# Local attention on one Trainium2 core: scores and values as 64x32 tiles of TensorE instead of 128x32 tiles over block-diagonal operands

## The chip, the cores and the metric

The kernel runs on one core of one Trainium2 chip. The metric is the device time of one execution in microseconds. The kernel before takes 6526.33 us, the median of 3 runs (6523.06 to 6526.98). All arithmetic that the change touches is in float32, but for the mask, which is added in bfloat16.

## What is computed

Four blocks follow each other on an activation of 2048 tokens by 128 channels: a recurrent block, a stack of local attention and feed-forward (six layers), full attention, and the same stack again. The code below is shortened and the names of the blocks are mine.

```python
# L0_ffn: a six-layer stack of windowed attention and a gated feed-forward block, used twice
def local_attention(q, k, v):          # 16 heads of 64, window w = 32
    bq, bk, bv = (t.reshape(b, h, nw, w, d) for t in (q, k, v))
    bk2, bv2 = look(bk), look(bv)      # the window before and the window itself: 64 keys
    sim = jnp.einsum('bhwie,bhwje->bhwij', bq, bk2) * QK_SCALE
    sim = jnp.where(mask, -jnp.finfo(sim.dtype).max, sim)
    attn = jax.nn.softmax(sim, -1)
    out = jnp.einsum('bhwij,bhwje->bhwie', attn, bv2)
    return out.reshape(b, h, n, d)

for i in range(DEPTH):                 # DEPTH = 6
    x = attn_layer(shift_tokens(x), Wqkv[i], q_scale[i], k_scale[i], Wo[i]) + x
    x = ffn_layer(shift_tokens(x), ln_g[i], ln_b[i], W1[i], b1[i], W2[i], b2[i]) + x
...
x = x + recurrent_block(layernorm(x))  # 2048 tokens of 128 channels
x = x + local_stack(layernorm(x))
x = x + full_attention(layernorm(x))   # 16 heads of 64
x = x + local_stack(layernorm(x))      # the same weights again
```

In the local attention each of the 16 heads scores a window of 32 queries against 64 keys, those of the window before and its own.

## The kernel before

The tokens lie in 16 tiles of 128. A **turn** of a stack handles a group of four tiles (GT) through one layer: attention on each tile, then the feed-forward block on the group. Six layers of four groups make 24 turns in each of the two stacks, 48 in all. Each engine has its own program, written out by hand, with semaphores between them (`Signal.wait`, line 52, whose register arithmetic shows as line 56); `tensor_turn`, `scalar_turn`, `vector_turn` and `gpsimd_turn` are the bodies of the loops.

For one tile the work is this. TensorE projects the tile to q, k and v (`project`, line 758, 128x512 matmuls). ScalarE squares q and k (948), VectorE multiplies them by the rotary tables (`products`, 1116) and sums the squares (1122), GpSimd adds the halves (1275, 1276) and takes the inverse root (1284), VectorE multiplies by it (1128). TensorE transposes q and k by pairs of heads (770), ScalarE copies them to `qT` and `kT` (962, 973). A pair of heads then fills the 128 partitions: head 0 of the pair on partitions 0 to 63, head 1 on 64 to 127.

`scores` (line 773) adds the mask with one 128x512 matmul for each half of the heads (782) and then does, for each pair of heads and each of the four windows, one matmul (786): 32 stationary columns (the window's queries), 128 contraction rows (both heads of the pair), and 128 moving columns, which are 64 keys for each of the two heads. So that the two heads don't mix, `kT` is block-diagonal: for head 0 the rows of head 1 are zero, and the other way round. The four windows write to the four groups of 32 output partitions. A tile has 8 pairs x 4 windows = 32 such matmuls. VectorE takes the maximum (1134) and subtracts it (1137), ScalarE the exponential (980), VectorE the sum (1142). TensorE transposes the probabilities (800), and `attend` (line 803) multiplies them by the values in the same manner (812), with `vbd`, a block-diagonal copy of the values that SyncE makes by DMA (`copy_values`, 677). VectorE divides by the sums (`divide`, 1150), TensorE transposes the context (825) and projects it (833), VectorE adds it to the residual (1179), and the same operation frees the bank that TensorE's next transposes need.

The zeros are written once per stack: `vbd` by GpSimd (1239, 1240), `kT` by VectorE (1073), with the semaphore `zeroed` behind them. `previous_keys` on GpSimd (1291) copies the last window of one tile's `kT` in front of the next tile's. The last quarter of a turn is the feed-forward block: transposes (879), statistics (1204 to 1214), transposes (885), 128x512 matmuls (894, 895), gelu, and the output matmuls (901). The order on TensorE within one tile of `tensor_turn` is:

```python
transpose_probabilities(pe, turn, j - 1)
project(pe, projected, n, "k")
transpose_qk(pe, turn, j, 1)
attend(pe, turn, j - 1)
project(pe, projected, n, "v")
transpose_context(pe, turn, j - 1)
scores(pe, turn, j)
project_out(pe, turn, j - 1)
```

Of the float32 matmuls each stands as two records in the trace, each with its own weight load: 32 matmuls are 64 records.

## Time and profile before

| | |
|---|---|
| median of 3 runs | 6526.33 us (6523.06 to 6526.98) |
| span of the profiled execution | 6521.8 us |
| time around the span, median less span | 4.5 us |
| TensorE matmul busy | 5578.1 us, 86% |
| VectorE busy | 5012.8 us, 77% |
| ScalarE busy | 3769.5 us, 58% |
| GpSimd busy | 3423.8 us, 52% |
| mean granted TensorE clock | 0.944 |
| first stack, full attention, second stack begin | from about 140, 2410 and 4386 us on |

The page gives no own time of the profiled execution besides its span, so the median stands beside it. The page's parts are read in this order: the busy shares and the 40 slices say which engine is full in which stage; the costliest groups say on what; the waits and the chain of work say which of it sets the end. A busy TensorE is not a TensorE at its peak, since the ends of matmuls are modelled.

### The profile page before, as it was taken

To read this page: it belongs to the slowest core of one execution; us is meant where nothing else is said; L and a number is where in the kernel's file an instruction comes from. 1 tells how busy PE (TensorE), PEld (TensorE's weight loads), DVE (VectorE), ACT (ScalarE), POOL (GpSimd) and SP (SyncE) were. 2 spreads that over 40 slices of the span, in tenths; PEclk is the share of its full clock that TensorE was granted. 3 is DMA by queue.
4 is the path that set the end of the run, shared out by engine and by line. 5 is a ranking of instruction groups with operands and counts; after the bars stand their busy time and mean duration, and the time that the engine had idled before them with its cause. 6 is when DMAs were issued, how large, how long until landed. Compare 5 with 4: busy or idle time off the path is not lost. (4 is left out here: it accounts for less than half of the span.)

```text
span 6521.8 us, 142043 instructions
## 1 busy us (share of the span) xinstructions
PE 5578.1 (86%) x49788; PEld 3877.4 (59%) x49788; DVE 5012.8 (77%) x6239; ACT 3769.5 (58%) x6856; POOL 3423.8 (52%) x2170
## 2 busy tenths in 40 slices
PE   3688888888888868998998999986888888888888
PEld 1455555555555546777777777764555555555555
DVE  4677777777777776887887888886778877778777
ACT  2455545554455536777777777763555555555554
POOL 1667667766666752210210211125777777777777
PEclk7899999999999989999999999998999999999999
DMA  1122121212212120000000000001221222121212
GB/s 37 46 51 65 45 60 50 65 50 56 51 49 67 49 52 2 2 3 2 3 3 1 3 3 1 1 18 55 51 68 45 67 51 65 48 68 49 64 51 61
DMA packets 184952, 257.28 MB, mean 39 GB/s; under 512 B 54984, under 2 KB 79940, under 8 KB 182468
## 3 DMA queue, kind: packets, MB, share of 16 engines
q1 hardware_dynamic: 184516, 251.14, 14.9%
q8 instruction: 313, 5.13, 0.4%
q14 instruction: 123, 1.01, 0.1%
HBM read 44.44 MB, written 1.05 MB: 7 GB/s over the span
## 5 line engine op out<-in xcount | busy, mean ns | idle before, releaser
L1116 DVE TENSOR_TENSOR f_prod<-ps,f_tab 128x2048 f32<-128x2048 f32 x394 | 901.4, 2288 | 459.7 <-ACT f_sq L948 448.5
L758 PE MATMUL ps<-f_wqkv,f_xs 128*128 128x512 f32 x2360 | 1186.8, 627 | 61.5 <-issue 38.1
L1284 POOL TENSOR_TENSOR f_stat<-f_stat,minus_half 128x16 f32<-128x16 f32 x394 | 1154.2, 2929 | 32.8
L1275 POOL TENSOR_TENSOR f_qk<-f_prod 128x512 f32<-128x512 f32 x394 | 504.0, 1279 | 764.5 <-DVE f_prod L1116 592.2
L1128 DVE TENSOR_TENSOR f_qk<-f_qk,f_stat 128x1024 f32<-128x1024 f32 x392 | 706.9, 1813 | 190.0 <-POOL f_stat L1284 188.5
L1765 DVE TENSOR_REDUCE b_mx<-ps 128x1 f32<-128x512 f32 x1028 | 685.6, 688 | 200.0 <-PE ps L1494 193.8
L1641 ACT ACTIVATE b_p_hi<-ps 128x512 fp32r<-128x512 f32 x1024 | 614.3, 600 | 285.0 <-PE ps L1502 273.1
L1760 DVE TENSOR_TENSOR b_p_lo<-ps,b_p_hi 128x512 fp32r<-128x512 f32 x1024 | 684.7, 683 | 53.1 <-ACT b_p_hi L1641 50.5
L1844 POOL TENSOR_TENSOR b_both<-b_qkv 128x1024 f32<-128x1024 f32 x36 | 68.2, 1894 | 1243.5 <-ACT b_qkv L1626 1243.5
L1502 PE MATMUL ps<-ident,b_pr 128*128 128x128 f32 x4096 | 639.0, 279 | 86.2 <-DVE b_p_lo L1760 64.8
L948 ACT ACTIVATE f_sq<-ps 128x1024 f32<-128x1024 f32 x394 | 404.0, 1025 | 521.8 <-PE ps L758 521.8
L1658 ACT ACTIVATE b_pr<-ps,b_nm 128x512 f32<-128x512 f32 x1024 | 699.7, 689 | 0.1
L758 PEld LDWEIGHTS ps<-f_wqkv,f_xs 128*128 128x128 f32 x2360 | 419.1, 198 | 420.1 <-issue 415.3
L1502 PEld LDWEIGHTS ps<-ident,b_pr 128*128 128x128 f32 x4096 | 473.4, 141 | 304.0 <-DVE b_p_lo L1760 255.7
L1276 POOL TENSOR_TENSOR f_qk<-f_prod 128x512 f32<-128x512 f32 x394 | 645.5, 1638 | 0.0
L1514 PE MATMUL ps<-b_p_hi,b_v 128*128 128x256 f32 x2048 | 568.2, 309 | 1.4
L980 ACT ACTIVATE f_pr<-f_pr 128x1024 f32<-128x1024 f32 x194 | 205.1, 1057 | 599.6 <-DVE f_pr L1137 598.2
L770 PE MATMUL ps<-ident,f_qk 128*128 128x128 f32 x3120 | 442.7, 278 | 113.3 <-DVE f_hT L1179 55.2
L770 PEld LDWEIGHTS ps<-ident,f_qk 128*128 128x128 f32 x3120 | 359.2, 142 | 272.7 <-issue 145.2
L1514 PE MATMUL ps<-b_p_lo,b_v 128*128 128x256 f32 x2048 | 511.5, 282 | 0.0
L1493 PE MATMUL ps<-b_k_hi,b_q 128*128 128x512 f32 x1028 | 476.5, 463 | 28.7 <-ACT b_pr L1658 27.7
L973 ACT ACTIVATE f_kT<-ps 64x512 f32<-64x512 f32 x776 | 457.9, 590 | 32.1 <-PE ps L770 22.8
(195 smaller groups left out, 11252.0 us busy)
## 6 DMA issues: line engine op xcount, KB each, us to landing
f_vbd<-f_vtok SPq DMA_DIRECT2D x1176, 128.0 KB, 2.3
f_vbd<-f_vtok SPq DMA_DIRECT2D x784, 64.0 KB, 2.0
f_wqkv<-in_Wqkv SPq DMA_DIRECT2D x14, 1536.0 KB, 8.1
f_wo<-in_Wo SPq DMA_DIRECT2D x12, 512.0 KB, 4.0
f_tabs<-in_tabs SPq DMA_DIRECT2D x2, 2048.0 KB
f_w<-in_W SPq DMA_DIRECT2D x12, 341.0 KB, 3.0
f_w<-in_W SPq DMA_DIRECT2D x24, 64.0 KB
b_w<-in_b_Wkv SPq DMA_DIRECT2D x18, 64.0 KB, 2.0
```

Of the source, the lines that this page charges most:

```text
L758: last = pe.matmul(dst[:, 512 * half:512 * half + 512], xs[:, j * P:(j + 1) * P], w, start=True, stop=True)
L770: last = pe.transpose(narrow_bank(use)[:, c * P:(c + 1) * P], src, ident[:])
L1116: v.tensor_tensor(prod[u][:], src.unsqueeze(2).broadcast_to([P, H, 2, DH]), tab[j % 2][:, u].unsqueeze(1).broadcast_to([P, H, 2, DH]), ALU ...
L1128: v.tensor_tensor(buf[:], buf[:], stat[:, j % 2, u, :].unsqueeze(2).broadcast_to([P, H, DH]), ALU.mult).then_inc(normed.sem, 1)
L1276: pool.tensor_tensor(dst[:, :, half:], src[:, :, 0, half:], src[:, :, 1, 0:half], ALU.add) \
L1284: pool.tensor_tensor(st, st, minus_half[:, 0:H], ALU.pow).then_inc(rinv.sem, 1)
L1502: last = pe.transpose(ps[:, PT_BANK + b % 2, k * P:(k + 1) * P], pr[i % 2][:, (KB * b + k) * P:(KB * b + k + 1) * P], ident[:])
L1514: last = pe.matmul(ps[:, C_BANK, 0:QG * P], v2[:, t, h2].rearrange("p r c -> p (r c)"), part[:, t].rearrange("p a b -> p (a b)"), start=(t ...
L1641: act.activation(p_hi[g % 2][:, KB * b:KB * b + KB, i % QG, :], ps[:, PT_BANK + b % 2, :].rearrange("p (a c) -> p a c", c=P), ACT.Copy) \
L1658: act.activation(pr[i % 2][:, 512 * b:512 * b + 512], ps[:, b, :], ACT.Exp, bias=nm[:, i % 2:i % 2 + 1], accum_out=rs[:, i // QG % 4, i % ...
L1760: v.tensor_tensor(p_lo[g % 2][where], ps[:, PT_BANK + b % 2, :].rearrange("p (a c) -> p a c", c=P), p_hi[g % 2][where].bitcast(F32), ALU.s ...
L1765: v.tensor_reduce(mx[:, i % 2, b:b + 1], ps[:, b, :], axis=AX.X, op=ALU.max).then_inc(bank_max.sem, 1)
```

## The change

`scores` and `attend` now use 64 contraction rows instead of 128. For each pair of heads and each window there are two matmuls, one for each head, on the row half where that head lies, with 64 moving columns instead of 128. The products with zeros are gone, and `kT` and `vbd` have half their size. The two row halves write to different banks: head 0 of every pair to the first bank of the wide slot, head 1 to the second. The two mask matmuls now stand together ahead of all the score matmuls. VectorE's `softmax` reads the scores in the new order and writes `pr` in the old one; `divide` does the same for the context. ScalarE's copy of `kT` is one 128-partition instruction for each half of the heads instead of two of 64 partitions, `previous_keys` copies half as much, the two memsets of `vbd` are gone and those of `kT` are half as long. A `settle`, an increment of a semaphore that nobody waits for, stands twice in each `attend`. The DMAs of `copy_values` keep their number and sizes.

```diff
--- before.py
+++ after.py
@@ -514,9 +514,9 @@
         stat = sb("stat", [P, 2, 2, H])
         qk = [[sb(f"qk{i}{u}", [P, H, DH]) for u in range(2)] for i in range(2)]
         qT = sb("qT", [P, HP, P])
-        kT = [sb(f"kT{i}", [P, HP, 2, WIN + P]) for i in range(2)]
+        kT = [sb(f"kT{i}", [P, HP, WIN + P]) for i in range(2)]
         vtok = [sb(f"vtok{i}", [P, 2, 512]) for i in range(2)]
-        vbd = [sb(f"vbd{i}", [P, NW, 2, 512]) for i in range(2)]
+        vbd = [sb(f"vbd{i}", [P, NW, 512]) for i in range(2)]
         pr = [sb(f"pr{i}", [P, H, 2 * WIN]) for i in range(2)]
         mx = sb("mx", [P, H])
         rs = [sb(f"rs{i}", [P, H]) for i in range(2)]
@@ -685,10 +685,10 @@
         for h2 in range(2):
             lo = DH * h2
 
-            sp.dma_start(vbd[a][lo:lo + WIN, 0, h2, :], vtok[b][P - WIN:P, h2, :]).then_inc(v_keys[a], 16)
-            sp.dma_start(vbd[a][lo + WIN:lo + DH, 0, h2, :], vtok[a][0:WIN, h2, :]).then_inc(v_keys[a], 16)
+            sp.dma_start(vbd[a][lo:lo + WIN, 0, :], vtok[b][P - WIN:P, h2, :]).then_inc(v_keys[a], 16)
+            sp.dma_start(vbd[a][lo + WIN:lo + DH, 0, :], vtok[a][0:WIN, h2, :]).then_inc(v_keys[a], 16)
             for w in range(1, NW):
-                sp.dma_start(vbd[a][lo:lo + DH, w, h2, :], vtok[a][WIN * (w - 1):WIN * (w + 1), h2, :]) \
+                sp.dma_start(vbd[a][lo:lo + DH, w, :], vtok[a][WIN * (w - 1):WIN * (w + 1), h2, :]) \
                     .then_inc(v_keys[a], 16)
 
     def v_keys_wait(eng, turn, j):
@@ -776,16 +776,17 @@
         dst = wide_slot(("s", j))
         qkT_sb.wait(pe, turn, 4 * j + 3)
         k_prev.wait(pe, turn, j)
-        for half in range(2):
-            bank = dst[:, 512 * half:512 * half + 512]
+        for h2 in range(2):
             mask = first_mask if j == 0 else masks[:, 1, :]
-            pe.matmul(bank, identb[:], mask, start=True, stop=False, skip_group_check=True)
-            for c in range(4):
-                hp = 4 * half + c
-                for w in range(NW):
-                    last = pe.matmul(bank[WIN * w:WIN * (w + 1), c * P:(c + 1) * P],
-                                     qT[:, hp, WIN * w:WIN * (w + 1)],
-                                     kT[j % 2][:, hp, :, WIN * w:WIN * (w + 2)],
+            pe.matmul(dst[:, 512 * h2:512 * h2 + 512], identb[:], mask, start=True, stop=False,
+                      skip_group_check=True)
+        for hp in range(HP):
+            for w in range(NW):
+                for h2 in range(2):
+                    rows = slice(DH * h2, DH * h2 + DH)
+                    last = pe.matmul(dst[WIN * w:WIN * (w + 1), 512 * h2 + DH * hp:512 * h2 + DH * (hp + 1)],
+                                     qT[rows, hp, WIN * w:WIN * (w + 1)],
+                                     kT[j % 2][rows, hp, WIN * w:WIN * (w + 2)],
                                      start=False, stop=True, skip_group_check=True)
         last.then_inc(s_ps.sem, 1)
 
@@ -808,11 +809,14 @@
         for hp in range(HP):
             if hp % 4 == 0:
                 pT_sb.wait(pe, turn, 2 * j + hp // 4)
+                settle(pe)
             for w in range(NW):
-                last = pe.matmul(dst[WIN * w:WIN * (w + 1), hp * P:(hp + 1) * P],
-                                 pT[:, hp, WIN * w:WIN * (w + 1)],
-                                 vbd[j % 2][:, w, :, hp * DH:(hp + 1) * DH],
-                                 start=True, stop=True)
+                for h2 in range(2):
+                    rows = slice(DH * h2, DH * h2 + DH)
+                    last = pe.matmul(dst[WIN * w:WIN * (w + 1), 512 * h2 + DH * hp:512 * h2 + DH * (hp + 1)],
+                                     pT[rows, hp, WIN * w:WIN * (w + 1)],
+                                     vbd[j % 2][rows, w, hp * DH:(hp + 1) * DH],
+                                     start=True, stop=True)
         last.then_inc(ctx_ps.sem, 1)
 
     def transpose_context(pe, turn, j):
@@ -968,12 +972,9 @@
             k_prev.wait(act, turn, j - 1)
             for half in range(2):
                 qkT_ps.wait(act, turn, 4 * j + 2 + half)
-                for h2 in range(2):
-                    rows = slice(DH * h2, DH * h2 + DH)
-                    last = act.activation(
-                        kT[j % 2][rows, 4 * half:4 * half + 4, h2, WIN:],
-                        narrow_bank(("kT", 2 * j + half)).rearrange("p (a b) -> p a b", b=P)[rows], ACT.Copy)
-                last.then_inc(qkT_sb.sem, 1)
+                act.activation(kT[j % 2][:, 4 * half:4 * half + 4, WIN:],
+                               narrow_bank(("kT", 2 * j + half)).rearrange("p (a b) -> p a b", b=P),
+                               ACT.Copy).then_inc(qkT_sb.sem, 1)
 
         def exponentials(turn, j):
             shifted.wait(act, turn, j)
@@ -1130,11 +1131,15 @@
 
         def softmax(turn, j):
             src = wide_slot(("s", j)).rearrange("p (h c) -> p h c", c=2 * WIN)
+            by_parity = "p (a two) c -> p two a c"
             s_ps.wait(v, turn, j)
             v.tensor_reduce(mx[:], src, axis=AX.X, op=ALU.max).then_inc(maxed.sem, 1)
             maxed.wait(v, turn, j)
             pT_ps.wait(v, turn, 2 * j - 3)
-            v.tensor_tensor(pr[j % 2][:], src, mx[:].unsqueeze(2).broadcast_to([P, H, 2 * WIN]),
+            v.tensor_tensor(pr[j % 2][:].rearrange(by_parity, two=2),
+                            src.rearrange("p (two a) c -> p two a c", two=2),
+                            mx[:].rearrange("p (two a) -> p two a", two=2).unsqueeze(3)
+                            .broadcast_to([P, 2, HP, 2 * WIN]),
                             ALU.subtract).then_inc(shifted.sem, 1)
 
         def sum_up(turn, j):
@@ -1147,9 +1152,10 @@
             ctx_ps.wait(v, turn, j)
             cT_ps.wait(v, turn, 2 * j - 1)
             inverted.wait(v, turn, j)
-            v.tensor_tensor(cn[:].rearrange("p (h c) -> p h c", c=DH),
-                            wide_slot(("ctx", j)).rearrange("p (h c) -> p h c", c=DH),
-                            rs[j % 2][:].unsqueeze(2).broadcast_to([P, H, DH]), ALU.mult) \
+            v.tensor_tensor(cn[:].rearrange("p (a two c) -> p two a c", two=2, c=DH),
+                            wide_slot(("ctx", j)).rearrange("p (two a c) -> p two a c", two=2, c=DH),
+                            rs[j % 2][:].rearrange("p (a two) -> p two a", two=2).unsqueeze(3)
+                            .broadcast_to([P, 2, HP, DH]), ALU.mult) \
                 .then_inc(ctx_sb.sem, 1)
 
         return products, norms, normalise, softmax, sum_up, divide
@@ -1236,10 +1242,8 @@
         for s in (tab_sb, clamped, rinv, rotated, k_prev, rstd_a, rstd_sb):
             s.start(pool, nth)
         pool.wait_ge(x_ready, 1)
-        pool.memset(vbd[0][:], 0.0)
-        pool.memset(vbd[1][:], 0.0).then_inc(zeroed, 1)
         layernorm_gpsimd(pool, var0, rstd0, small, minus_half, nth + 1)
-        pool.wait_ge(zeroed, 2 * nth + 2)
+        pool.wait_ge(zeroed, nth + 1)
         pool.wait_ge(consts, 16 * N_CONSTS * (nth + 1))
         pool.wait_ge(h0, 4 * nth + 4)
         tables(pool, base, 0, 0, 0)
@@ -1288,7 +1292,7 @@
         qkT_sb.wait(pool, turn, 4 * j - 1)
         s_ps.wait(pool, turn, j - 2)
         settle(pool)
-        pool.tensor_scalar(kT[j % 2][:, :, :, 0:WIN], kT[1 - j % 2][:, :, :, P:P + WIN], decay[:, 0:1],
+        pool.tensor_scalar(kT[j % 2][:, :, 0:WIN], kT[1 - j % 2][:, :, P:P + WIN], decay[:, 0:1],
                            None, ALU.mult).then_inc(k_prev.sem, 1)
 
     def gpsimd_turn(pool, turn, layer, g):
```

The `zeroed` waits count `nth + 1` instead of `2 * nth + 2` on all engines.

TensorE, the body of the turn, one tile (values by 812 or 816, scores by 786 or 787). Before:

```order
L812 MATMUL ps<-f_vbd,f_pT 32x128 x32
L56 ISA
L758 MATMUL ps<-f_wqkv,f_xs 128x512 x2
L56 REGISTER_ALU
L825 MATMUL ps<-ident,f_cn 128x128 x4
L56 REGISTER_ALU
L825 MATMUL ps<-ident,f_cn 128x128 x4
L56 REGISTER_ALU
L782 MATMUL ps<-f_masks,identb 128x512
L786 MATMUL ps<-f_kT,f_qT 32x128 x16
L782 MATMUL ps<-f_masks,identb 128x512
L786 MATMUL ps<-f_kT,f_qT 32x128 x16
```

The same place in the changed kernel:

```order
L816 MATMUL ps<-f_vbd,f_pT 32x64 x64
L56 ISA
L758 MATMUL ps<-f_wqkv,f_xs 128x512 x2
L56 REGISTER_ALU
L829 MATMUL ps<-ident,f_cn 128x128 x4
L56 REGISTER_ALU
L829 MATMUL ps<-ident,f_cn 128x128 x4
L56 REGISTER_ALU
L781 MATMUL ps<-f_masks,identb 128x512 x2
L787 MATMUL ps<-f_kT,f_qT 32x64 x64
```

Nothing else changes place on TensorE: the second mask moves ahead of the first half of the scores, and the small matmuls double in number and halve in moving columns.

ScalarE, between the squares of q or k (948, now 952) and the copy of the values (955, now 959); `f_kT` is the copy of the transposed keys. Before:

```order
L948 ACTIVATE f_sq<-ps 128x1024
L56 REGISTER_ALU
L56 ISA
L973 ACTIVATE f_kT<-ps 64x4x128 x2
L56 REGISTER_ALU
L973 ACTIVATE f_kT<-ps 64x4x128 x2
```

The same place in the changed kernel:

```order
L952 ACTIVATE f_sq<-ps 128x1024
L56 REGISTER_ALU
L56 ISA
L975 ACTIVATE f_kT<-ps 128x4x128
L56 REGISTER_ALU
L975 ACTIVATE f_kT<-ps 128x4x128
```

Two instructions of twice the partitions stand where four stood; the order is the same.

## Rows read from the trace of the kernel before

**Rows 1.** Page, part 1: busy time of each engine, share of the span, instructions.

```profile
PE 5578.1 (86%) x49788; PEld 3877.4 (59%) x49788; DVE 5012.8 (77%) x6239; ACT 3769.5 (58%) x6856; POOL 3423.8 (52%) x2170
```

**Rows 2.** Windows: a turn in each stack; busy us (records) by engine, PEclk, DMA share, GB/s.

```profile
1679.00:1770.00 91.00, 76.72 (x786) 50.48 (x786) 66.90 (x64) 45.54 (x68) 62.24 (x42) 0.92 0.19 49
5240.40:5324.40 84.00, 73.73 (x788) 48.00 (x787) 67.01 (x64) 45.67 (x69) 62.35 (x42) 0.98 0.19 50
```

**Rows 3.** Timeline, PE, one turn: start us, us, engine, line, operation, count [idle before <-releaser].

```profile
5251.29 0.38 PE L782 MATMUL ps<-f_masks,identb 128*128 128x512 bf16 x1
5251.60 1.08 PE L786 MATMUL ps<-f_kT,f_qT 128*32 128x128 f32 x32
...
5253.94 2.05 PE L833 MATMUL ps<-f_cT,f_wo 128*128 128x128 f32 x16
...
5262.59 1.95 PE L812 MATMUL ps<-f_vbd,f_pT 128*32 128x128 f32 x64
5264.47 1.98 PE L758 MATMUL ps<-f_wqkv,f_xs 128*128 128x512 f32 x4
5267.24 1.09 PE L825 MATMUL ps<-ident,f_cn 128*128 128x128 f32 x8 [0.79 <-DVE f_cn L1150]
...
5285.48 1.09 PE L825 MATMUL ps<-ident,f_cn 128*128 128x128 f32 x8 [1.99 <-DVE f_cn L1150]
...
5301.45 1.09 PE L825 MATMUL ps<-ident,f_cn 128*128 128x128 f32 x8 [0.51 <-DVE f_cn L1150]
...
5308.53 0.66 PE L879 MATMUL ps<-ident,f_xf 128*128 128x128 f32 x4
...
5334.45 1.09 PE L825 MATMUL ps<-ident,f_cn 128*128 128x128 f32 x8
```

**Rows 4.** Timeline, DVE, the same turn.

```profile
5254.08 1.23 DVE L1134 TENSOR_REDUCE f_mx<-ps 128x16 f32<-128x1024 f32 x1 [1.22 <-PE ps L786]
...
5260.36 2.29 DVE L1116 TENSOR_TENSOR f_prod<-ps,f_tab 128x2048 f32<-128x2048 f32 x1 [1.03 <-ACT f_sq L948]
...
5265.90 1.22 DVE L1150 TENSOR_TENSOR f_cn<-ps,f_rs 128x1024 f32<-128x1024 f32 x1
...
5275.35 1.67 DVE L1128 TENSOR_TENSOR f_qk<-f_qk,f_stat 128x1024 f32<-128x1024 f32 x1 [1.72 <-POOL f_stat L1284]
...
5333.11 1.21 DVE L1150 TENSOR_TENSOR f_cn<-ps,f_rs 128x1024 f32<-128x1024 f32 x1
```

**Rows 5.** Timeline, POOL, the same turn.

```profile
5262.82 1.29 POOL L1275 TENSOR_TENSOR f_qk<-f_prod 128x512 f32<-128x512 f32 x1 [3.54 <-PE ps L770]
...
5272.32 2.93 POOL L1284 TENSOR_TENSOR f_stat<-f_stat,minus_half 128x16 f32<-128x16 f32 x1
```

**Rows 6.** Timeline, ACT, the same turn.

```profile
5262.82 2.41 ACT L973 ACTIVATE f_kT<-ps 64x512 f32<-64x512 f32 x4
...
5307.81 0.63 ACT L943 ACTIVATE f_xf<-f_hT 64x512 f32 x1
```

**Rows 7.** Timeline, PE, records begun by 5202.32 us, then by 5202.42 us.

```profile
5202.19 0.32 PE L786 MATMUL ps<-f_kT,f_qT 128*32 128x128 f32 x4
...
5202.19 0.43 PE L786 MATMUL ps<-f_kT,f_qT 128*32 128x128 f32 x8
```

**Rows 8.** Line L56 from 5200.85 to 5201.15 us, TensorE's sequencer: count, duration, first and last start.

```profile
L56 PEldq ALU_OP  x3: 32/32/32, 5200.9 to 5201.1; - x3
```

**Rows 9.** Timeline, PE, end of a turn of the first stack.

```profile
1775.02 1.96 PE L800 MATMUL ps<-ident,f_pr 128*128 128x128 f32 x8 [4.45 <-issue]
```

**Rows 10.** Waits: engine, line <- releaser: us in total, times, longest us.

```profile
PE ps L800 <- issue: 88.8, 23, 4.7
```

**Rows 11.** Timeline, start of the first stack.

```profile
157.06 2.90 POOL L200 TENSOR_TENSOR small<-small,minus_half 128x16 f32<-128x16 f32 x1 [7.29 <-DVE small L192]
...
165.14 2.19 DVE L1073 MEMSET f_kT<- 128x2560 f32 x1 [0.48 <-issue]
...
172.26 0.29 ACT L939 ACTIVATE f_xs<-f_xs,f_carried 64x1 f32<-64x1 f32 x1 [5.55 <-DVE f_masks L1084]
```

4 lines of the change are left out of this document (2 added, 2 removed).

## The prediction

> **What bounds the kernel now.** I read the busy shares first: TensorE is busy 86% of the span and VectorE 77%, so either could be the bound [rows 1]. Only the two stacks are touched, so I then read single turns. A turn of the second stack takes about 84 us, with TensorE busy 73.7 and VectorE 67.0; one of the first takes 91.0 us for the same work [rows 2]. The third view, the timeline of one turn, decides. In it each tile begins where TensorE transposes the context (L825), which waits for VectorE's division (L1150). The spacing of these starts divides the turn into four parts [rows 3]: A, 5250.37 to 5267.24 us; B, to 5285.48; C, to 5301.45; D with the feed-forward block, to 5334.45.
>
> - In A the scores set the pace: VectorE sat idle 1.22 us until they were there (L1134), and what follows on it waits on through ScalarE's square, 1.03 us [rows 4].
> - In B and C a loop of VectorE and GpSimd sets it. There the maximum follows VectorE's own work without a gap, and VectorE waits 1.72 us for GpSimd's root [rows 4], which GpSimd began at 5272.32 after a chain started at 5262.82 by TensorE's key transposes in A [rows 5]. TensorE waits 1.99 and 0.51 us for the division in B and C [rows 3].
> - In D the transposes L879 begin at 5308.53 [rows 3], and ScalarE's shifted copy, which they need, ended at 5307.81 + 0.63 = 5308.44 [rows 6]: the scores are late by 0.09 us only. The division that ends D runs from 5333.11 to 5334.32 [rows 4], TensorE takes it up at 5334.45 [rows 3]: the values are late by 0.13 us only.
>
> **What one step costs, before and after.** Scores: from the first mask at 5251.29 to the next operation at 5253.94, 2.65 us. Values: 5262.59 to 5264.47, 1.88 us [rows 3]. The records inside come four at a time: by 5202.32 four have begun, by 5202.42 eight, 0.11 us for each four [rows 7], which are the four column groups side by side. 64 records are 16 such steps, 1.7 us; the other 0.2 us of the 1.88 lie at the change to the next full-size matmul.
>
> After, a step has 128 records of 64 columns. If eight tiles run side by side and half the columns take half the time, 128 / 8 x 0.055 = 0.9 us; this is the lower end. The sequencer has to bring them too: three register operations lie within 0.2 us [rows 8], and between them stand eight transposes of the program's order, 16 records. That is 0.2 / 16, with the rounding of both ends 9 to 16 ns a record and its weight load, so 128 of them are 1.2 to 2.0 us. It is the upper end of a working pack. Since TensorE's queue holds records ahead while it works off the slow matmuls in front, I take 1.1 us, near the lower of the two.
>
> - Scores after: second mask 0.2 us (estimate, at most the 0.31 from mask to scores), 0.31 from mask to scores, 1.1, and 0.2 at the end, 1.8 us. One of two mask stretches with its change of shape goes. **Gain 0.84 us** of 2.65.
> - Values after: 1.1 + 0.2 = 1.3 us, **gain 0.58** of 1.88.
> - TensorE is relieved of 4 x (0.84 + 0.58) = 5.7 us a turn, 273 us over 48 turns. But the path gets little of it: in A the scores' 0.84, covered by VectorE's idle 1.22; in B and C nothing, because the VectorE-GpSimd loop stays; in D 0.09 and 0.13. The values in A are hidden too, since the division at 5265.90 follows VectorE's own products [rows 4] and TensorE already waits 0.79 us for it [rows 3]. Sum 0.84 + 0.22 = 1.06 us a turn, **-51 us** over 48.
> - The `kT` memsets halve: 2.19 us each [rows 11] to about 1.1, two in each stack, and ScalarE's first copy, from which TensorE starts, waited 5.55 us for what stands behind them [rows 11]: **-4 us**. GpSimd's memsets of `vbd` lie before a wait of 7.29 us for VectorE [rows 11]: 0.
> - ScalarE's key copies go from 2.41 us [rows 6] to between 1.2 and 2.41. They end in A at 5265.23, before the next scores anyway: 0. If that cover went, a later copy would delay the scores of the next tile. `previous_keys` halves on GpSimd, which then idles before its next chain (3.54 us [rows 5]): 0.
> - VectorE's subtraction and division in the new order move the same 1024 elements: 0, at 1.2 us each. At worst they would take the 2.29 us of a 2048-element operation [rows 4], which I don't expect, since runs of 64 elements stay whole.
> - The two `settle`s per `attend` are sequencer work while the queue is full: 0. With the cover gone they cost at most 0.05 to 0.1 us each.
> - The clock. A turn at clock 0.98 takes 84.0 us. One at 0.92 takes 91.0 of which 4.45 is the stall below, so 86.5: 2.5 us for 0.06 [rows 2, 9]. A less busy TensorE may stand longer at the lower level. I put 0.005 on it, 0.2 us a turn, **+10 us**; bounds are -0.02 and +0.03 of clock, -40 to +60 us.
>
> Sum: 6521.8 - 51 - 4 + 10 = 6477 us of span. The median of the runs lies 4.5 us above the span, so I forecast **6481 us**.
>
> **A rule that speaks against it.** What the trace shows is one record and its weight load each 27 ns on average, in groups of four [rows 7]; it has no smaller ones. The Trainium skill, page TensorEngine Tiling (Array Packing), section Instruction Overhead, gives every matmul about 60 cycles of overhead and advises not to take a tiling factor from a dimension that is already small, which is what halving 128 columns does. By its figure a step of 128 records would take, as an estimate, 128 x 25 ns = 3.2 us instead of my 1.1.
>
> **Rivals.**
>
> 1. **Records come one after another as fast as now, not faster.** Weight loads or issue then hold 0.11 / 4 = 0.027 us a record [rows 7], 128 are 3.4 us. Scores would take 0.2 + 0.31 + 3.4 + 0.2 = 4.1 us, 1.5 more, values 3.6, 1.7 more. On the path: A 1.5 for scores and 1.7 less the wait of 0.79 for values; B nothing, behind waits of 1.72 and 1.99; C 1.7 less 0.51; D 1.4 and 1.6. Together 6.6 us a turn, +317 and -4 for the memsets: **6840 us**, slower. It decides from about 15 ns a record on, where a step takes as long as today. For it: four times 27 ns is exactly today's period, so the trace can't tell a limit by weight loads from one by columns. Against it: the four records of a group begin within a few hundredths of a microsecond, and the sequencer passed 9 to 16 ns a record [rows 8]. The rule above is this mechanism.
> 2. **Row halves don't overlap, or issue is at its slow end.** The pack then takes 1.7 us as before, and only the mask stretch is saved, some 0.3 us in A: 6526 - 15 - 4 + 10 = **6517 us**, no change.
> 3. **Fetching instructions.** In the first stack TensorE stood 4.45 us at the head of the loop with nothing to wait for [rows 9]; 23 such waits are 88.8 us [rows 10], 22 of them in the first stack. The loop body grows by 256 matmuls. If the second stack gets the stall too, 24 x 4.45 = 107 come on the forecast: **6588 us**. If the first loses it, 89 less: **6392 us**. Nothing in the profile says which way it falls.
> 4. **All of TensorE's gain reaches the end**: 273 us off. The waits for VectorE in B, C and D speak against it; under 2 in 100.
>
> **Chances.** Forecast with its bounds of clock and pack, 0.45 (6430 to 6510). Stall gone, 0.10. Stall spread, 0.13. Rival 1, 0.15. Rival 2, 0.17, half of it within the bound. A measurement of this kernel can tell about 0.2% (13 us) from no change. So faster 0.57, same 0.13, slower 0.30. The range for 8 in 10 is 6395 to 6620; it takes in the forecast, rival 2 and the spread stall, and leaves out rival 1 and the far end of the lost stall. The forecast's own range is 6430 to 6510.
>
> **What would show it.** Right: L787 and L816 each start 128 records within 1.0 to 1.3 us, in groups of eight; scores 1.8 us and values 1.3 us to the next operation; waits of TensorE at the context's transposes grow in B and C to about 2.6 and 1.1 us; turns of the second stack near 83 us, VectorE's busy time unchanged; ScalarE less busy by up to 230 us. Wrong: a step over 1.7 us (rival 1 or 2, told apart by 27 or 14 ns a record), "issue" waits of 4 us in the second stack (rival 3), VectorE's L1139 or L1155 over 1.3 us, or a clock under 0.92.

## The result and the profile after

The changed kernel takes **6585.56 us**, the median of 4 runs (6580.61 to 6594.33), against 6526.65 us (6523.06 to 6528.46) for the kernel before. The ratio is 1.0104, 95% interval 1.0087 to 1.012: slower by 59 us, where 6481 us was forecast. The ratios here and below are to runs of the kernel before that were timed beside the version in question. The profiled execution has a span of 6578.8 us, 57 more than before.

The page of the kernel after, parts 1 and 3 (busy us, share of the span, instructions; queue: packets, MB, share of 16 engines):

```profile
span 6578.8 us, 191155 instructions
PE 5418.6 (82%) x74298; PEld 3796.4 (58%) x74492; DVE 4993.2 (76%) x6239; ACT 3526.7 (54%) x6468; POOL 3287.9 (50%) x2166
q8 instruction: 688, 11.27, 0.7%
```

Against [rows 1] every engine is less busy, TensorE by 160 us, and yet the span is longer. Queue q8 carries instructions. Its row in the page of before is this one:

```profile
q8 instruction: 313, 5.13, 0.4%
```

The two steps that were rebuilt became as short as forecast. Timeline of TensorE after, the turn in the second stack that answers to [rows 3]:

```profile
5244.65 1.09 PE L829 MATMUL ps<-ident,f_cn 128*128 128x128 f32 x8 [0.48 <-DVE f_cn L1155]
5245.79 0.38 PE L781 MATMUL ps<-f_masks,identb 128*128 128x512 bf16 x1
5246.10 1.54 PE L787 MATMUL ps<-f_kT,f_qT 64*32 64x64 f32 x128
5247.57 2.05 PE L837 MATMUL ps<-f_cT,f_wo 128*128 128x128 f32 x16
...
5256.41 1.51 PE L816 MATMUL ps<-f_vbd,f_pT 64*32 64x64 f32 x128
5257.85 1.98 PE L758 MATMUL ps<-f_wqkv,f_xs 128*128 128x512 f32 x4
5261.06 1.09 PE L829 MATMUL ps<-ident,f_cn 128*128 128x128 f32 x8 [1.23 <-DVE f_cn L1155]
...
5279.27 1.09 PE L829 MATMUL ps<-ident,f_cn 128*128 128x128 f32 x8 [2.55 <-DVE f_cn L1155]
...
5295.23 1.09 PE L829 MATMUL ps<-ident,f_cn 128*128 128x128 f32 x8 [1.08 <-DVE f_cn L1155]
```

The scores take 5247.57 - 5245.79 = 1.78 us (2.65 before), the values 1.44 (1.88 before). The parts between starts of L829 are A 16.41 us, B 18.21, C 15.96. [Rows 3] give 16.87 (from the start of A at 5250.37), 18.24 and 15.97: nothing got longer here. What got longer is the join of one turn to the next, further on in the same timeline:

```profile
5318.38 2.74 PE L905 MATMUL ps<-f_uT,f_w 128*128 128x512 f32 x6
5324.09 1.09 PE L801 MATMUL ps<-ident,f_pr 128*128 128x128 f32 x8 [2.97 <-issue]
5325.01 3.38 PE L758 MATMUL ps<-f_wqkv,f_xs 128*128 128x512 f32 x4
```

L801 is the first work in the body of TensorE's loop over turns. TensorE stands 2.97 us before it and no engine holds it ("issue"); then the four projections take 3.38 us where they take 1.88 elsewhere. The granted clock was 1.00 over the pause and over L801 and 0.54 over these projections, so mostly at the lower of its two levels, 1.2 GHz. Their window, with the columns of [rows 2]:

```profile
5325.01:5328.39 3.38, 3.38 (x7) 1.31 (x6) 0.00 (x0) 0.85 (x2) 0.00 (x0) 0.54 0.00 0
```

Together 4.5 us. These are TensorE's waits on "issue" in the stacks' code (us in total, times, longest); L787, L758 and L837 stand inside a turn, and experiments 5 and 6 come back to them:

```profile
PE ps L801 <- issue: 140.1, 48, 4.6
...
PE ps L787 <- issue: 60.3, 31, 6.1
PE ps L758 <- issue: 60.0, 32, 5.6
...
PE ps L837 <- issue: 25.5, 8, 4.7
```

At the loop's head it was 23 times in all before, 22 of them in the first stack [rows 10]; now it is 48, one in each turn of both stacks. The windows of a turn in the second stack, with the columns of [rows 2], say the same: 88.51 us where 84.00 were, with VectorE's 67.33 us of work close to the 67.01 before.

```profile
5218.89:5307.40 88.51, 72.27 (x1294) 46.75 (x1298) 67.33 (x65) 41.27 (x60) 60.09 (x43) 0.94 0.19 48
```

The balance, from the starts of the transposes L885 (before) and L889 (after) in each turn. What follows the last of them is 25 us in every kernel and is left out. "Middle" runs from the last turn of the first stack over full attention to the first turn of the second.

| kernel | up to turn 1 | first stack, 23 spacings | middle | second stack, 23 spacings |
|---|---|---|---|---|
| before | 310 | 2083 (median 91.1) | 2160 | 1944 (median 84.5) |
| after | 304 | 2060 (88.4) | 2142 | 2047 (88.6) |

So -6, -23, -18 and **+103**: the second stack lost 4.5 us a turn, and the first, which always had the stall, kept it and gained only 23.

### The profile page after: what moved, and what is told of

Read it like the earlier page. It is cut to its first block and busy times, and to the rows that moved or that the text cites. A ratio compares the mean times of both kernels' runs of the same rounds, so it can differ in the third digit from the quotient of the medians.

```text
span 6578.8 us, 191155 instructions
## 1 busy us (share of the span) xinstructions
PE 5418.6 (82%) x74298; PEld 3796.4 (58%) x74492; DVE 4993.2 (76%) x6239; ACT 3526.7 (54%) x6468; POOL 3287.9 (50%) x2166
## 3 DMA queue, kind: packets, MB, share of 16 engines
q8 instruction: 688, 11.27, 0.7%
## 5 line engine op out<-in xcount | busy, mean ns | idle before, releaser
L758 PE MATMUL ps<-f_wqkv,f_xs 128*128 128x512 f32 x2360 | 1213.7, 638 | 65.5 <-issue 60.0
L1279 POOL TENSOR_TENSOR f_qk<-f_prod 128x512 f32<-128x512 f32 x394 | 522.9, 1327 | 971.7 <-DVE f_prod L1117 791.1
L758 PEld LDWEIGHTS ps<-f_wqkv,f_xs 128*128 128x128 f32 x2360 | 426.8, 201 | 415.1 <-issue 391.6
L1280 POOL TENSOR_TENSOR f_qk<-f_prod 128x512 f32<-128x512 f32 x394 | 644.4, 1636 | 0.0
L1123 DVE TENSOR_REDUCE f_stat<-f_sq 128x16 f32<-128x1024 f32 x394 | 476.2, 1209 | 0.0
```

The costliest lines, as they stand in the source:

```text
L758: last = pe.matmul(dst[:, 512 * half:512 * half + 512], xs[:, j * P:(j + 1) * P], w, start=True, stop=True)
L1280: pool.tensor_tensor(dst[:, :, half:], src[:, :, 0, half:], src[:, :, 1, 0:half], ALU.add) \
```

## The experiments

**The theory (F).** TensorE keeps a limited part of its program at hand, and a loop body that is too long for it is fetched anew in each turn. In the trace TensorE has 1649 instructions in a turn of the kernel before and 2675 in one after, where a few matmul records are missing; with them it is about 1650 and 2680. Each float32 matmul is two weight loads and two matmuls, so 256 more matmuls are 1024 more instructions. The transfers of q8 move 11.27 MB in 688 packets, 16 KB each. Transfers of q8 from 1000 to 2000 us (first stack) of the kernel before:

```profile
q8 instruction: 82, 1.34, 0.6%
```

From 5000 to 6000 us (second stack) there is no such row. In the kernel after both stretches read alike:

```profile
q8 instruction: 135, 2.21, 0.9%
```

The instruction that stands still can be named as well. L738 is the loop over turns, and its COMPARE_BRANCH is the jump back (duration in ns, min/median/max). In the second stack of the kernel after, in the second stack before, and in the first stack before:

```profile
L738 PEldq COMPARE_BRANCH  x24: 83/3356/3932, 4518.6 to 6566.0; - x24
L738 PEldq COMPARE_BRANCH  x23: 76/215/234, 4564.6 to 6424.9; - x23
L738 PEldq COMPARE_BRANCH  x22: 82/3684/4878, 322.1 to 2223.0; - x22
```

The jump takes 3.4 to 3.7 us in the two stacks that stall and 0.2 us in the one that does not, and in the kernel after, TensorE's first matmul behind it typically starts 2.1 us after the end of a packet of q8.

The Trainium skill, page Runtime: NRT & Kernel Launch, section Instruction fetch mechanics, gives TensorE a store of 128 KiB, 2048 instructions, refilled in blocks of 16 KiB, 256 instructions; a packet of q8 is one such block. It also states that a taken branch stalls until its target is fetched, unless the target is in the current window of two pages. The long jumps above agree with such a stall; the second stack of the kernel before does not agree with the window, for it jumps back over 1650 instructions in 0.2 us with no transfer at all, and the measurement decides.

The rivals were the data path on VectorE (D) and the mere number of records (Q).

**1. The branch named ahead.** Both kernels, on line 738; an instruction at the head of each pass tells TensorE which branch will close it.

```diff
-            with pe.Fori(0, NG) as g:
+            with nc.Fori(0, NG, 1, engines=OrderedEngineSet([pe.engine]), hint_back_edge=True) as g:
```

> The changed kernel; the one edit is that each pass of TensorE's loop over turns begins by naming the branch that closes it, so that its target can be fetched ahead of the jump. Nothing that is computed changes. Theory F (fetching): TensorE's turn has grown from 1649 to 2675 recorded instructions and no longer stays in its instruction store, in either stack; so it is fetched anew each turn and TensorE stands at the loop's head for 3 to 4.6 us, 48 times, 140 us in all. Then the wait of L801 on 'issue' goes from 140 us to under 30, the number of instruction transfers stays near 135 per ms in both stacks, and the time falls by 60 to 120 us, to 6465 to 6525. Rival D (data path): the turns of the second stack are longer since VectorE's regrouped subtraction and division, or the waits for cn, come later, and TensorE's gap at the head of a turn is only where that shows; then nothing changes, 6575 to 6595. Rival Q (records): 1026 more records a turn cost TensorE time wherever they stand; nothing changes either.

> The kernel before, with the same single edit at TensorE's loop over turns. Theory F: only its first stack is fetched anew each turn (82 instruction transfers in 1000 to 2000 us, none in 5000 to 6000 us), with a stall of 4.45 us at the loop's head in 22 of 24 turns. The stall goes: turns of the first stack fall from 91 us to 86 to 88, those of the second stay at 84.0 to 84.5, and the time falls by 60 to 110 us, to 6415 to 6465. Rivals D and Q: the first stack is slower than the second for its data (other projections' placement, first masks), nothing changes, 6520 to 6532.

Measured: the changed kernel **6395.92 us** (ratio to before 0.9804, interval 0.9779 to 0.983), the kernel before **6395.98 us** (0.9806, 0.9782 to 0.9831). D and Q fall: an edit that touches no data takes 190 us from the changed kernel. Both times, and the first-stack turns of the kernel before, came out below the ranges of F, which had priced the pause and not the slow clock behind it. The join of turns in the changed kernel, timeline of TensorE, and its row of waits:

```profile
5272.45 2.74 PE L905 MATMUL ps<-f_uT,f_w 128*128 128x512 f32 x6
5275.03 1.04 PE L801 MATMUL ps<-ident,f_pr 128*128 128x128 f32 x8
5275.90 1.88 PE L758 MATMUL ps<-f_wqkv,f_xs 128*128 128x512 f32 x4
```

```profile
PE ps L801 <- issue: 12.2, 10, 4.7
```

Neither the pause nor the slow projections are left, and the jump back of L738 takes 0.4 us (median in the second stack) for 3.4. The price was 140.1 - 12.2 = 128 us of standing and some 1.5 us a turn of slow clock behind it. A turn of the second stack is 83.63 us long, below the 84.00 of [rows 2]:

```profile
5177.34:5260.97 83.63, 70.47 (x1294) 46.38 (x1299) 67.34 (x65) 41.29 (x60) 60.13 (x43) 0.96 0.21 53
```

In the kernel before the transfers go too, which F had not said, from 313 to 124 (page, part 3), and the turns of its first stack become as short as those of the second (medians 84.7 and 84.6 us):

```profile
q8 instruction: 124, 2.03, 0.1%
```

In the changed kernel 646 of the 688 transfers are left: there the hint takes away the pause and not the fetching.

**2. The place of the loop, inner loop.** `head_slot={pe.engine: 0}` in place of the hint, so that the inner loop begins at slot 0 of a block of 256 instructions.

> The kernel before; the one edit is that TensorE's loop over turns starts at slot 0 of a block of 256 instructions in both stacks. Theory F in its precise form: the body (1649 recorded instructions, 6.4 blocks) lies over 7 blocks or over 8 by where it starts, the store keeps 7 and not 8 with the block behind the loop; so now both stacks are resident. Instruction transfers in 1000 to 2000 us fall from 82 to under 5, turns of the first stack become 84 to 85 us as those of the second, and the time falls by 24 x 6 = 145 us, to 6370 to 6400. Rival F2 (fetching, but placement does not matter; the first stack is fetched for another reason): as before, 6520 to 6532. Rival D: as before.

> The changed kernel with TensorE's loop over turns at slot 0 of a block in both stacks. Theory F: 2675 instructions are 10.4 blocks and fit from no slot, so that instruction transfers stay at 11 to 12 a turn (about 135 per ms) in both stacks, the waits of L801 stay near 140 us, and the time is 6570 to 6600. If the time falls by over 40 us instead, the store is larger than the theory says and the placement alone did the harm.

Measured: before with it **6482.66 us** (0.994, 0.9921 to 0.996), after with it 6591.02 us (1.0104, 1.0078 to 1.0129). The changed kernel is as F says: this place doesn't help 10.5 blocks, 137 transfers per ms. The first was half a miss: three of four turns of the first stack fell to 84.2 to 85.1 us, but each fourth, in both stacks, took 92.6 to 93.9 us:

```profile
PE ps L800 <- issue: 72.7, 12, 6.6
```

Four turns are a layer. The reading was that the outer loop's head had been left in the block ahead of the inner loop, so that its span was 8 blocks. The next pair tests it.

**3. The place of the loop, outer loop.** The same argument on line 737, with slot 0, from which 1650 instructions reach into the 7th block (1650 / 256 = 6.4), and with slot 160, from which they reach into the 8th (1810 / 256 = 7.1).

> The kernel before; the one edit is that TensorE's outer loop (over layers), whose body holds the inner loop, starts at slot 0 of a block of 256 instructions in both stacks. With the inner loop at slot 0 the outer one's head was left in the block ahead, so that its span was 8 blocks, and each fourth turn stood 6.5 us. Theory F7 (a loop whose span is at most 7 blocks stays in the store): now both loops lie in 7 blocks; no instruction transfer in 1000 to 2000 us nor in 5000 to 6000 us, no wait of L800 on 'issue' but the first, every turn 84.1 to 85.6 us, 6385 to 6405. Rival F-jump (the outer loop's jump always pays, wherever it lies): as with the inner loop at slot 0, 6475 to 6490.

> The kernel before, with TensorE's outer loop at slot 160 of a block in both stacks, so that the 1650 instructions of the inner body lie over 8 blocks in both. No tile is changed. Theory F7: the second stack now behaves as the first always did, with 7 to 8 transfers a turn, 4.5 us of stall at the loop's head and turns of 90 to 92 us in both stacks; the time rises by 24 x 6.3 = 150 us over before, to 6640 to 6690, more than the change itself cost. Rival (the size of the body decides, not its placement): 6515 to 6535.

Measured: slot 0 **6390.8 us** (0.9799, 0.978 to 0.9818), slot 160 **6618.63 us** (1.0144, 1.0125 to 1.0164). At slot 0 both stretches have no row of q8, and of its waits on "issue" at L800 these are left:

```profile
PE ps L800 <- issue: 10.5, 6, 4.9
```

At slot 160 the same program, not one tile changed, loses 92 us; its second stack goes from 1944 to 2062 us (in a profiled execution of 6639.8 us, the longest of four). Rows of its waits and of q8 from 5000 to 6000 us:

```profile
PE ps L800 <- issue: 155.7, 40, 5.2
```

```profile
q8 instruction: 84, 1.38, 0.6%
```

So 7 blocks stay and 8 don't. Where the two stacks of the unchanged kernel lie was set by no edit; that its first lies over 8 blocks is the reading that fits, and is not shown. Nor is it shown why the hinted kernel before fetched nothing: the hint adds an instruction and so moves the code, and no run tells that from the hint itself. The expected 6640 to 6690 was a little too dear, since 8 of the 48 turns had no pause.

**4. The halves of the change**, scores or values alone, no branch named (the lines of the diff that touch `kT`, `scores` and the subtraction, or `vbd`, `attend` and the division).

> The kernel before with the score part of the change alone (score tiles by row halves, keys without zeros, the regrouped subtraction); values as before. Neither loop's branch is named ahead. The body of TensorE's inner loop is 2162 instructions, 8.4 blocks of 256. Theory F7: over 7 blocks nothing stays resident, so that both stacks stall at the loop's head in every turn (L800's wait some 48 times), with 9 to 10 instruction transfers a turn in both; the second stack's turns go from 84.5 to 88 to 90 us and the time is 6570 to 6630, although only half of the tiles were split. Rival D (the change's data path costs it, in two halves): half of the loss, 6540 to 6570, and no instruction transfers in the second stack.

> The kernel before with the value part of the change alone (value tiles by row halves, values without zeros, the regrouped division, one more settle per tile half); scores as before. The body is 2168 instructions, 8.5 blocks. Theory F7: as scores alone, stalls at the head of every turn in both stacks, 6570 to 6630. Rival D: 6540 to 6570, no transfers in the second stack.

Measured: scores alone 6609.65 us (1.0139, 1.0109 to 1.0168), values alone 6631.9 us (1.0167, 1.0137 to 1.0197). The second is 2 us over its range. Each half alone loses more than both together: 8.4 and 8.5 blocks already stall 48 times, and there is less gain to set against it. Waits of the scores' kernel, and of the values' kernel:

```profile
PE ps L801 <- issue: 143.5, 48, 4.7
```

```profile
PE ps L800 <- issue: 152.2, 48, 4.5
```

A cost that grows with the number of changed tiles can't do this: +83 and +105 don't add up to +59.

**5. The stall that was left.** With the inner branch named, each fourth turn of the changed kernel still took 87 to 91 us. First guess, the outer loop's branch:

```diff
-        with pe.Fori(0, DEPTH) as layer:
+        with nc.Fori(0, DEPTH, 1, engines=OrderedEngineSet([pe.engine]), hint_back_edge=True) as layer:
```

> The changed kernel with the closing branches of both of TensorE's loops (turns and layers) named ahead. With that of the inner loop alone each fourth turn still took 87 to 91 us, with a stall of 3 to 6 us inside a turn (L837, L787) next to the turn of the layer. If the outer jump causes it (theory J), the fourth turns fall to 84 to 85 us and the time by 12 x 5 = 60 us, to 6325 to 6345. If the stall is that TensorE runs through a block of 256 instructions, all of it 64x32 tiles, in 1.5 us, faster than a block is fetched (theory S), it stays: 6385 to 6405.

> The kernel before with both of TensorE's loops named ahead, the pair to the run above. With the inner loop alone named no turn was over 85.6 us, so nothing is left for the outer one: 6390 to 6402 in both theories. The difference to the changed kernel with the same edit is what the tiles themselves give.

Measured: 6412.97 us (0.9831, 0.9813 to 0.985) for the changed kernel, 6397.09 us (0.9808, 0.979 to 0.9827) for the one before. The guess falls: the fourth turns stay at 87 to 92 us, and the hint on both loops is no better than on one; that the time lies 8 us above the range of the rival theory S, with a first stack of 1993 us instead of 1972, was not followed up. The timeline of the changed kernel with the inner hint shows where the pause lies, inside a turn, and the DMA queue's row above it what had begun just before:

```profile
4617.23 0.36 SPq L672 DMA_DIRECT2D f_wqkv<-in_Wqkv  x1
```

```profile
4619.58 1.58 PE L787 MATMUL ps<-f_kT,f_qT 64*32 64x64 f32 x128
4621.09 1.27 PE L837 MATMUL ps<-f_cT,f_wo 128*128 128x128 f32 x9
4625.66 1.87 PE L837 MATMUL ps<-f_cT,f_wo 128*128 128x128 f32 x7 [3.29 <-issue]
```

L672 loads the next layer's Wqkv once per layer, 1536 KB:

```profile
DMA to landing us min/median/max: 7.3/8.2/9.3
```

The trace has the start and end of every packet, and they show what TensorE waits for. The 128 packets of 12 KB of this load run from 4618.21 to 4625.24; one packet of q8 starts at 4622.81 and ends at 4624.22; TensorE goes on at 4625.66, 1.44 us later. In the last layer the load is issued at 6315.57, its packets run from 6316.55 to 6323.03, that of q8 from 6322.89 to 6324.21, and TensorE, which has stood 4.96 us, goes on at 6325.66, again 1.4 us later. All 12 layers read so: the packet of instructions starts only when most or all of the weights have passed, and TensorE follows its end by 1.3 to 1.7 us. Theory W says that the instructions queue behind the weights; the next pair tests it.

**6. The weight load made small.** This pair leaves out most of the weights: the later layers compute with the first layer's other columns, so it is a probe and not a version to use.

```diff
-            sp.dma_start(wqkv[:], d["Wqkv"][(layer + 1) % DEPTH]).then_inc(wqkv_ld, 16)
+            sp.dma_start(wqkv[:, 0:128], d["Wqkv"][(layer + 1) % DEPTH][:, 0:128]).then_inc(wqkv_ld, 16)
```

> The changed kernel with the inner loop's branch named ahead, and the load of the next layer's Wqkv cut from 1536 KB to its first 128 columns (64 KB); the later layers so compute with the first layer's other columns. Every instruction of the five engines is otherwise the same. With the whole load one turn of each layer had a stall of 4 to 5 us inside it (L837 in the second stack, up to 6.3 at L787 in the first), at a time at which that load kept 93% of the DMA engines busy while TensorE needed its next block of instructions. Theory W (the fetch queues behind the weights): the 5 us stalls go, the fourth turns fall from 87 to 91 us to 84 to 86, and the time by 12 x 5 = 60 us, to 6330 to 6350. Theory S (TensorE runs through blocks of small tiles faster than they come): they stay, 6385 to 6400.

> The control to the run above: the kernel before with the inner loop's branch named ahead and the same cut of the Wqkv load to 64 KB (the later layers compute with the first layer's other columns). It fetches little and no turn of it was over 85.6 us, so both theories expect no change from 6396: 6385 to 6400. The difference to the run above is then what the tiles give where fetching costs nothing: theory W has it at 45 to 60 us for the changed kernel, theory S at none.

Measured: **6339.85 us** (0.9724, 0.9696 to 0.9753) for the changed kernel, 6406.01 us (0.9824, 0.9796 to 0.9853) for the one before. Theory W holds, S falls for the long pauses. The control is 6 us over its range. The same place in the same layer, behind the same nine records:

```profile
4590.15 1.27 PE L837 MATMUL ps<-f_cT,f_wo 128*128 128x128 f32 x9
4591.92 1.05 PE L837 MATMUL ps<-f_cT,f_wo 128*128 128x128 f32 x7 [0.51 <-issue]
```

0.51 us are left of 3.29, with the same number of instruction transfers (645 and 646). The instruction packet ahead of it ran from 4588.89 to 4590.44, and TensorE follows its end by 1.48 us as before. At this load the whole change is worth 6406.01 - 6339.85 = 66 us. That is not yet the tiles alone: 17 us of it lie in the middle, and the fetching that is left still stops TensorE for short times in the changed kernel, at L787 for 36.6 us in all (29 times, at most 1.8 us), where its control has no such row. For these short stops theory S is not excluded.

**7. A version that computes everything.** The load in three pieces of 512 KB, for queries, keys and values, with the inner branch named:

```diff
-            sp.dma_start(wqkv[:], d["Wqkv"][(layer + 1) % DEPTH]).then_inc(wqkv_ld, 16)
+            for u in range(3):
+                if u:
+                    sp.wait_ge(wqkv_ld, layer * 48 + ((nth * (DEPTH + 1) + 1) * 48 + 16 * u))
+                    settle(sp)
+                sp.dma_start(wqkv[:, u * INNER:(u + 1) * INNER],
+                             d["Wqkv"][(layer + 1) % DEPTH][:, u * INNER:(u + 1) * INNER]) \
+                    .then_inc(wqkv_ld, 16)
```

In `tensor_turn` a wait for its piece stands before each of `project` "q", "k" and "v" of the last tile.

> The changed kernel with the inner loop's branch named ahead, and the next layer's Wqkv loaded in three pieces of 512 KB (queries, keys, values), each issued when the last has landed, TensorE waiting for each piece at its first use. The whole reference is computed. With the load cut to 64 KB the stall of 3 to 6 us inside each fourth turn was gone and the time 6340 us. Theory W (a block of instructions comes only behind the weights under way): the block now waits for a third of the load at most, 2 to 3 us; the fourth turns are 84 to 87 us and the time 6345 to 6375, under both kernels. Rival P (pieces land too late: three landings of 3 to 4 us take 9 to 12 us where the whole took 9.3, and SyncE's wait holds up the copies of values behind it): TensorE then stands before L758 instead and the time stays 6385 to 6410.

> The control: the kernel before with TensorE's outer loop at slot 0 (nothing fetched in the loops, 6391 us) and the same load in three pieces. Theory W: there is no fetch to be held up, so 6385 to 6400; the difference to the run above is then what the split tiles give in a kernel whose fetches cost little, 15 to 50 us. If the pieces themselves cost (rival P), it is above 6400.

Measured, medians of five: **6364.23 us** (0.9744, 0.9729 to 0.976) for the changed kernel, 6405.14 us (0.9808, 0.9793 to 0.9822) for the control. The first is the fastest version of all that compute the whole reference, 2.6% under the kernel before. The pause at the same place, now L845:

```profile
4618.13 1.05 PE L845 MATMUL ps<-f_cT,f_wo 128*128 128x128 f32 x7
4619.99 1.27 PE L845 MATMUL ps<-f_cT,f_wo 128*128 128x128 f32 x9 [0.82 <-issue]
```

The control is 5 us over its range. It took 14 us more than the same kernel without the pieces (6390.8 us), but against the runs beside them the two stand at 0.9808 and 0.9799, with intervals that overlap, so a cost of the pieces (rival P) is neither shown nor excluded. At equal loads the change gives 41 us. The changed kernel's first stack stays 35 us longer than its second; why was not followed up.

The main versions side by side, with the columns of the table above (the stretches are from the profiled execution, the time is the median):

| kernel | first stack | middle | second stack | time, us |
|---|---|---|---|---|
| before, branch named | 1951 | 2160 | 1947 | 6396.0 |
| before, outer loop at slot 0 | 1948 | 2160 | 1943 | 6390.8 |
| before, outer loop at slot 160 | 2078 | 2160 | 2062 | 6618.6 |
| after, branch named | 1972 | 2140 | 1955 | 6395.9 |
| after, branch named, small load | 1938 | 2141 | 1929 | 6339.9 |
| before, branch named, small load | 1958 | 2158 | 1953 | 6406.0 |
| after, branch named, load in pieces | 1963 | 2143 | 1928 | 6364.2 |

## Why the prediction was wrong

**The step that failed is the sum itself: it has no term for fetching instructions.** It put the effect of 256 more matmuls on the loop body at nothing and kept the stall apart as rival 3, with a chance of 0.13, on the sentence "Nothing in the profile says which way it falls". In its place the runs show 48 stalls at the loop's head, 140.1 us of standing and 4.5 us a turn with the slow clock behind it, which took the second stack from 1944 to 2047 us; naming the branch took 190 us off the changed kernel.

The trace of the kernel before did say it. The rows of q8, 82 transfers in the first stack and none in the second, and the jump back of 3.7 us in one and 0.2 us in the other, show a body that stays at hand in one place and not in the other; and the order of instructions gives its growth, 1024 instructions or 4 blocks. A longer body can't become easier to keep. The other half of rival 3, that the first stack loses its stall, needed the longer body to fit from some starting place; where 7 blocks stay and 8 don't, 10.5 fit from none.

That rival 3 named 6588 us and 6585.6 came is partly luck. It took 4.45 us for each stall, the one of [rows 9]; the mean of [rows 10] is 3.9 us and the mean after is 2.9. The slow clock behind the stall, 1.5 us in the turn above, was not in it and makes up the difference. Its second stack was some 15 us too cheap, and the middle, at nothing in the sum, gave 18 us back.

Point by point:

- **Scores, gain 0.84 us: right.** 1.78 us measured, 1.8 forecast. **Values, gain 0.58: a little less**, 0.44. The packs start their 128 records within 1.3 to 1.6 us, 10 to 12 ns each, inside the bounds of 9 to 16, and in groups of eight as forecast. TensorE's records of a pack of values that have begun by 5256.48 us, then by 5256.54:

```profile
5256.41 0.29 PE L816 MATMUL ps<-f_vbd,f_pT 64*32 64x64 f32 x8
5256.41 0.34 PE L816 MATMUL ps<-f_vbd,f_pT 64*32 64x64 f32 x16
```

  By the starts in the trace the first groups of eight follow each other by 80, 55 and 56 ns, the forecast's lower end; behind the first 32 records many come 16 to 17 ns apart. So the pack seems to meet both limits that the prediction worked out, one after the other. Rivals 1 (27 ns) and 2 (1.7 us) are out. The Trainium skill, page TensorEngine Tiling (Array Packing), section Instruction Overhead, gives about 60 cycles of overhead for a matmul, from which the prediction estimated 3.2 us a step. The measured 1.3 to 1.6 us decide against it for these tiles.
- **Which parts get the gain: right in B, too much in A.** C and D follow in the next point. In the turn above B and C stayed, with the waits at the context's transposes at 2.55 and 1.08 us (forecast 2.6 and 1.1), and A gave 0.46 us instead of 0.84. The scores took 0.87 us less, but the first mask began 1.14 us after the start of A and not 0.92, and VectorE's maximum 0.33 us after TensorE's next operation and not 0.14, so that it came only 0.46 us earlier:

```profile
5247.90 1.23 DVE L1136 TENSOR_REDUCE f_mx<-ps 128x16 f32<-128x1024 f32 x1 [0.77 <-PE ps L787]
```

  The values' 0.44 went into TensorE's wait for the division, 0.79 to 1.23 us, as forecast.
- **The sum, -51 us, was of the right size, by parts that were not.** With the small load (experiment 6) the 46 spacings of the two stacks differ by 1958 + 1953 - 1938 - 1929 = 44 us, 0.96 a turn against 1.06 forecast. By the mean spacings of L825 and L829 in the second stack A gave 0.50, B 0.02, C 0.66 and D -0.18, where 0.84, 0, 0 and 0.22 were forecast. Why D lost and C gained stays open.
- **The memsets, -4 us: about -12.** Those of `kT` gave more than forecast: ScalarE's wait behind them went from 5.55 to 2.88 us before each stack, -5.3. GpSimd's memsets of `vbd`, put at 0 for GpSimd's own wait, held up VectorE. The second stack's start before (GpSimd, then VectorE), and VectorE after:

```profile
4389.61 3.51 POOL L1240 MEMSET f_vbd<- 128x4096 f32 x1
4389.81 3.34 DVE L184 TENSOR_SCALAR small<-small 128x16 f32<-128x16 f32 x1
4352.28 0.17 DVE L184 TENSOR_SCALAR small<-small 128x16 f32<-128x16 f32 x1
```

  The small operation on VectorE ends with the memset, in both stacks, and takes 0.17 us in every kernel without it, the values' half alone among them: 3.2 us before each stack, -6.3. All 6 us of the first row of the balance are these two.
- **The middle, -18 us, was not in the sum.** 6 us are the memsets before the second stack and 3 its first turn. The other 9 lie in the full attention, whose code the change doesn't touch: at the head of its four passes TensorE waits for ScalarE, 21.7 us in all before and 14.7 after. ScalarE itself stands there on "issue" (before, after):

```profile
ACT L1658 <- issue: 13.8, 3, 4.6
ACT L1662 <- issue: 7.1, 3, 2.4
```

  These 9 us come with the scores alone and not with the values alone, nor with TensorE's code moved to slot 160; and it is the scores' half that shortens ScalarE's program. So ScalarE seems to pay for fetching too, at the head of its own loop; no run separates it.
- **VectorE's regrouped operations, 0: right.** Its busy time in a turn is 67.33 us, and L1139 and L1155 take 1.22 and 1.21 us on average, within 0.01 us of L1137 and L1150.
- **Key copies and `previous_keys`, 0 on the path: right.** ScalarE is 243 us less busy ("up to 230"); the operation on `kT` of GpSimd went from a median of 2.54 to 1.90 us, and nothing waits for it in either trace.
- **The clock, +10 us: a fall came, but for another reason.** The granted clock of the second stack (4500 to 6280 us) fell from 0.96 to 0.93, with the pauses at the loop's head. Without them it is 0.95 (branch named) and 0.96 (small load as well), so TensorE's lighter load cost little or nothing.
- **The time around the span, 4.5 us, was too much.** It set the median of several executions against the span of one; in the changed kernel the profiled execution took 6580.6 us with a span of 6578.8, 1.8 less.

## What to carry to other kernels

Before unrolled work is cut into more and smaller instructions, count the instructions in the loop body of that engine, and look in the profile for instruction transfers inside the loop and at the duration of its closing branch. If there are transfers in one place and none in another, the body is near the edge of what the engine keeps, and growth can cost a stall in every pass. Name the closing branch or place the outermost loop on a block before judging the tiles; here either of the two was worth 130 us in the kernel before, twice what the change could give. Where a body must be fetched anyway, try large loads in pieces: here a block of instructions waited behind the load that was under way, and pieces brought the changed kernel from 6395.9 to 6364.2 us.

## What the runs showed of the hardware

- A loop of TensorE whose outermost span was 7 blocks of 256 instructions ran without any instruction transfer in either stretch (6390.8 us). Over 8 blocks (slot 160) 84 transfers per ms came, 7 to 8 in a turn of some 90 us: all blocks and not one. The body of 10.5 blocks had 135 per ms, 12 a turn.
- A jump back whose target has to be fetched took 3.4 to 3.7 us (median), one without transfers 0.2 us.
- Naming the closing branch took the pause away from the body of 10.5 blocks but left its transfers (688 to 646). In the kernel before the transfers went too, from 313 to 124 in all, with no turn over 85.6 us; the reason is open.
- A pause of 3 us cost more than itself: the next projections ran at a granted clock of 0.54, 3.38 us for 1.88.
- Instruction packets wait behind a large load: 3.29 us of standing behind 1536 KB, 0.82 behind pieces of 512 KB, 0.51 behind 64 KB, and TensorE goes on 1.3 to 1.7 us after the end of the packet.
- Tiles on the two row halves beside four column groups start in groups of eight: 128 records of 64x32 tiles in 1.3 us, where 64 records of 128x32 tiles, in groups of four, take 1.7 (first start to last start of a pack of values).
- A VectorE operation of 0.17 us took 3.34 us while GpSimd's memset of 3.51 us ran, and ended with it.
